# Four graph layers on eight cores: row minima of the attention scores taken from the transposed scores by one block-transposing VectorE instruction

### What does this kernel compute?

```python
# layer 0 (stream "A" of the kernel)
logits = einsum('bhqd,bhkd->bhqk', q, k) / sqrt(DK)
logits = logits + log(clip(adj, 1e-8, None))[:, None, :, :]
attn = softmax(logits, axis=-1)
out = einsum('bhqk,bhkd->bhqd', attn, v)
# layer 2 (stream "B")
scores = einsum('bihd,bjhd->bhij', Q, K) / sqrt(hd)
soul_bias = a[:, :, None] + c[:, None, :] + b_g          # a = x @ w_g[:D], c = x @ w_g[D:]
scores = scores + (soul_bias + log(adjacency + 1e-9))[:, None, :, :]
attn = softmax(scores, axis=-1)
```

### What was edited?

The natural scores and their reduction bank by bank are dropped. `max` becomes one VectorE minimum over the four banks of transposed scores (128 x 2048), with `apply_transpose`: it turns 32x32 blocks and leaves, for each query, one minimum for each of the four blocks of 32 keys. `turn_shift` transposes those on TensorE, and `shift` now has two VectorE instructions: a minimum over the four blocks of keys, and the spreading product as before. The subtraction contracts over 16 rows in place of 4 or 8. In layer 2 the column terms and the row terms are both added to the transposed scores by one matmul for each bank before the minimum is taken; `move` is gone, the row and column terms are prepared by three GpSimd instructions (`cols`) in place of four ScalarE ones, and `turn_rows` has three ScalarE instructions in place of one. The scores of a group may lie in banks 0 to 3 or in banks 4 to 7, and hold all four from `scores_t` to `weigh`. Shift rows and row terms have one buffer where there were two. All five order lists are new, as is the order of the weight loads, and nine small matmuls that only filled TensorE's time (`WARM`) are gone.

```diff
-NATURAL_BANKS, TURNED_BANKS = (0, 1, 2, 3), (4, 5, 6, 7)
+SLOTS, BLOCK, MAXES = 16, 32, 1
@@ ORDER["tensor"], two groups of layer 0
-        (1, "scores", "A", 0, 0), (1, "scores", "A", 1, 0), (1, "scores", "A", 2, 0), (1, "scores", "A", 3, 0),
-        ...
-        (1, "scores_t", "A", 0, 4), (1, "scores_t", "A", 1, 4), (1, "scores_t", "A", 2, 4), (1, "scores_t", "A", 3, 4),
-        (1, "scores_t", "A", 4, 4),
+        (1, "scores_t", "A", 0, 0), (1, "scores_t", "A", 1, 0), (1, "scores_t", "A", 2, 0), (1, "scores_t", "A", 3, 0),
+        (1, "v", "0", 0, 4), (2, "k", "0", 0, 5), (0, "den", "A", 0, 7), (1, "turn_shift", "A", 0, 6),
+        (0, "bias_fold", "3", 0, 4), (0, "use", "A", 0, 5), (1, "shift_terms", "A", 0, 0),
+        ...
+        (2, "scores_t", "A", 0, 4), (2, "scores_t", "A", 1, 4), ...
@@
-WARM = {
-    (3, "turn_p", "3", 0): 2, (5, "mask", "3", 0): 2, (7, "mask", "3", 0): 2,
-    (6, "turn_p", "3", 0): 3,
-}
@@ the bank is free again when
-    if name == "scores":
-        return ("maxed_A", HALF * g + NATURAL_BANKS.index(b) + 1) if where == "A" else ("moved_ready_B", g + 1)
-    if name == "scores_t":
-        return f"weighed_{where}", HALF * g + TURNED_BANKS.index(b) + 1
+    if name in SCORE_STEPS:
+        return f"weighed_{where}", HALF * g + b % HALF + 1
@@ GpSimd
+                    elif name == "cols":
+                        ...
+                        pool.tensor_tensor(soul[:, :, :], v["B"][:, G.odd, :, DIM:WIDE],
+                                           soul_b.unsqueeze(1).broadcast_to([P, GROUP, 2]), ALU.add).then_inc(soul_ready, 1)
+                        ...
+                        pool.tensor_tensor(high.bitcast(F32R), exact, one[:, :].unsqueeze(2).broadcast_to([P, HALF, 2 * GROUP]),
+                                           ALU.mult).then_inc(soul_hi_ready, 1)
+                        ...
+                        pool.tensor_tensor(soul_cols[:, :, 2 * GROUP:4 * GROUP], exact, high, ALU.subtract
+                                           ).then_inc(soul_cols_ready, 1)
@@ ScalarE, v of layer 2
-                            if n == GROUP - 1:
-                                ...
-                                act.activation(soul[:, G.odd, :], v["B"][:, G.odd, :, DIM], ACT.Identity, ...)
-                                act.activation(c_cols[:, :, UNITS:UNITS + GROUP].bitcast(F32R), ..., ACT.Copy)
-                                for g in range(GROUP):
-                                    act.activation(c_cols[:, :, UNITS + GROUP + g], c_cols[:, :, UNITS + g], ACT.Identity, ...)
@@ ScalarE, turn_rows
-                        act.activation(c_rows[:, G.odd, :], bank[b][:, 0:P], ACT.Copy).then_inc(c_rows_ready, 1)
+                        act.activation(key_rows[:, :], bank[b][:, 0:P], ACT.Identity,
+                                       bias=minus_row_pick[:, 0:1], scale=row_pick[:, 1:2])
+                        for g in range(GROUP):
+                            last = act.activation(query_rows[:, g:UNITS:GROUP, :],
+                                                  bank[b][:, 0:P].unsqueeze(1).broadcast_to([P, UNITS // GROUP, P]),
+                                                  ACT.Identity, bias=minus_pick[:, 1, g:g + 1], scale=pick[:, 0, g:g + 1])
+                        last.then_inc(c_rows_ready, 1)
@@ VectorE
                     elif name == "max":
-                        dve.wait_ge(filled[NATURAL_BANKS[0]], fills.after(G, "scores", where, LAST_SCORES[where]))
-                        ...
-                        dve.tensor_reduce(to, bank[NATURAL_BANKS[n]].rearrange("p (u m) -> p u m", u=UNITS),
-                                          axis=AX.X, op=ALU.min).then_inc(maxed[where], 1)
-                    elif name == "move":
-                        ...
-                        for g in range(GROUP):
-                            last = dve.tensor_scalar(shift_cols["B"][:, :, of_g], banks[:, 0:HALF, of_g], ...)
+                        scores, scored = score_banks(where, G)
+                        dve.wait_ge(scored, ...)
+                        some = slice(n * HALF // MAXES, (n + 1) * HALF // MAXES)
+                        dve.tensor_reduce(shift_cols[where][:, some, 0:SLOTS], scores[:, some, :].rearrange("p r (c q) -> p r c q", q=BLOCK),
+                                          axis=AX.X, op=ALU.min, apply_transpose=True).then_inc(maxed[where], 1)
                     elif name == "shift":
                         dve.wait_ge(filled[b], fills.after(G, "turn_shift", where, 0))
+                        dve.tensor_reduce(low[where][:, :], bank[b][:, 0:P].rearrange("p (c q) -> p q c", q=BLOCK),
+                                          axis=AX.X, op=ALU.min).then_inc(lowered[where], 1)
                         ...
-                        dve.tensor_tensor(shift_rows[where][:, G.odd, :, :], bank[b][:, 0:P].unsqueeze(1).broadcast_to([P, UNITS, P]),
-                                          unit_mask[:, :].unsqueeze(2).broadcast_to([P, UNITS, P]), ALU.mult
+                        dve.tensor_tensor(shift_rows[where][:, :, :].rearrange("p u (c q) -> p (u c) q", q=BLOCK),
+                                          low[where][:, :].unsqueeze(1).broadcast_to([P, SLOTS, BLOCK]),
+                                          unit_mask[:, :].unsqueeze(2).broadcast_to([P, SLOTS, BLOCK]), ALU.mult
                                           ).then_inc(shift_ready[where], 1)
@@ TensorE
-            def scores(s, u, G):
-                ...
-                    last = pe.matmul(bank[NATURAL_BANKS[r]][:, cols(u)], qt[s][row_group(r), G.odd, half, cols(g)],
-                                     kt[s][row_group(r), G.odd, half, cols(g)], start=(s == "A" or u == 0),
-                                     stop=(s == "A"), skip_group_check=True)
             def column_terms(G):
                 pe.wait_ge(c_rows_ready, G.no + 1)
-                for g in range(GROUP):
-                    for r in range(HALF):
-                        last = pe.matmul(bank[NATURAL_BANKS[r]]..., minus_pick[part, g, :], c_rows[part, G.odd, :]..., ...)
+                for r in range(HALF):
+                    part = row_group(r, 4 * GROUP)
+                    last = pe.matmul(score_banks("B", G)[0][:, r, :], key_rows[part, :], query_rows[part, :, :],
+                                     start=False, stop=False, skip_group_check=True)
             def shift_terms(s, G):
                 pe.wait_ge(shift_ready[s], G.no + 1)
                 for r in range(HALF):
-                    part = row_group(r, UNITS if s == "A" else 2 * UNITS)
-                    last = pe.matmul(bank[TURNED_BANKS[r]][:, :], minus[part, :] if s == "A" else c_rows[part, G.odd, :],
-                                     shift_rows[s][part, G.odd, :, :], start=False, stop=True, skip_group_check=True)
+                    part = row_group(r, SLOTS)
+                    last = pe.matmul(score_banks(s, G)[0][:, r, :], minus[part, :], shift_rows[s][part, :, :],
+                                     start=False, stop=True, skip_group_check=True)
```

More of the change, by code:

```diff
@@ L294 @@
-WARM = {
-    (3, "turn_p", "3", 0): 2, (5, "mask", "3", 0): 2, (7, "mask", "3", 0): 2,
-    (6, "turn_p", "3", 0): 3,
[11 rows of a table added]
+        (0, "constant_products", "", 0, 1), (2, "den", "A", 0, 0), (3, "scores_t", "A", 0, 4),
[75 rows of a table added]
+    ],
+    "vector": [
+        (0, "turn_x", "0", 0), (0, "lo", "k0", 0), (0, "lo", "q0", 0), (0, "unit_mask", "", 0),
+        (0, "lo", "v0", 0), (0, "scale_bias", "q0", 0), (0, "max", "A", 0), (0, "shift", "A", 0),
+        (0, "out_bias", "", 0), (0, "weigh", "A", 0), (0, "weigh", "A", 1), (0, "weigh", "A", 2),
+        (0, "weigh", "A", 3), (1, "max", "A", 0), (0, "den", "A", 0), (1, "shift", "A", 0), (0, "lo", "o0", 0),
+        (1, "weigh", "A", 0), (1, "weigh", "A", 1), (0, "beta_col", "", 0), (0, "b1_col", "", 0),
+        (0, "offset_col", "", 0), (0, "pick", "", 0), (0, "scale", "A", 0), (1, "weigh", "A", 2),
[5 rows of a table added]
+        (0, "minus_pick", "", 0), (0, "score_constant", "3", 1), (3, "shift", "A", 0), (1, "out_proj", "0", 1),
+        (2, "scale", "A", 0), (3, "weigh", "A", 0), (0, "minus_gamma", "", 0), (3, "weigh", "A", 1),
+        (3, "weigh", "A", 2), (3, "weigh", "A", 3), (1, "norm", "", 0), (0, "turn_x", "1", 0),
+        (0, "lo", "f1", 0), (3, "den", "A", 0), (4, "max", "A", 0), (0, "lo", "qk1", 1),
+        (0, "score_constant", "1", 1), (0, "lo", "qk1", 0), (0, "lo", "v2", 0), (4, "shift", "A", 0),
+        (0, "row_pick", "", 0), (3, "scale", "A", 0), (0, "lo", "soul", 0), (1, "turn_x", "1", 0),
+        (4, "weigh", "A", 0), (4, "weigh", "A", 1), (4, "weigh", "A", 2), (4, "weigh", "A", 3),
+        (0, "mask", "1", 0), (0, "row_pick", "", 1), (4, "den", "A", 0), (5, "max", "A", 0),
+        (0, "leak", "1", 0), (5, "shift", "A", 0), (2, "out_proj", "0", 0), (0, "inv", "1", 0),
```

(202 more changed lines are left out.)

113 lines of the change are left out of this document (29 added, 84 removed), and 393 rows, old and new, of the table ORDER.

### What does the profiler show before the change?

How to read it: one execution, slowest core, us unless ns; L and a number is a source line. 1 busy time by engine, 2 the same in 40 slices (tenths; PEclk the granted TensorE clock), 3 DMA queues, 4 the chain that set the end, 5 groups by cost and what they waited for, 6 DMA issues and landing times.

```text
span 238.8 us, 8621 instructions; the slowest of 8 cores (234.3 to 238.8 us)
## 1 busy us (share of the span) xinstructions
PE 226.9 (95%) x3386; PEld 207.9 (87%) x3386; DVE 185.5 (78%) x411; ACT 164.3 (69%) x443; POOL 85.9 (36%) x110
## 2 busy tenths in 40 slices
PE   7999999998999999989999999999998999899973
PEld 7999998987998889879899999989887999788962
DVE  2167779966999799968699689778876778799863
ACT  4447545486574589895687979998957584866861
POOL 5030625255361553445012751702223525232430
PEclk9999999999999999999999999999999999999999
DMA  5990442172442001410301001001110110003022
GB/s 139 259 325 33 88 90 71 49 189 76 93 117 74 13 12 59 103 56 3 91 4 44 3 4 44 3 13 34 48 47 1 41 52 27 23 0 125 15 88 88
DMA packets 16567, 15.77 MB, mean 66 GB/s; under 512 B 1936, under 2 KB 12176, under 8 KB 16528
## 3 DMA queue, kind: packets, MB, share of 16 engines
q1 hardware_dynamic: 16528, 15.23, 22.9%
HBM read 9.20 MB, written 2.10 MB: 47 GB/s over the span
## 4 chain that ended last, share of the span: by engine, by line
PE 72%; DVE 8%; DMA 6%; SPq 5%; issue 4%; POOL 2%; ACT 1%; DVEq 0%; POOLq 0%; ACTq 0%
PE banks L1211 12%; PE banks L1212 10%; PE banks L1213 10%; PE banks L1437 6%; PE banks L1277 6%; PE banks L1304 5%; PE banks L1349 5%; PE banks L1332 4%; SPq L663 4%; DMA inv_wide_A<-inv_A 3%; PE banks L1446 2%; PE banks L1431 2%; DMA adj<-adj_dram 2%; PE banks L1425 2%; DVE weights_A L1116 2%
## 5 line engine op out<-in xcount | busy, mean ns | idle before, releaser
L811 ACT ACTIVATE banks<-banks 128x512 f32<-128x512 f32 x64 | 34.2, 585 | 18.0 <-PE banks L1314 17.7
L1088 DVE TENSOR_REDUCE shift_cols_A<-banks 128x4 f32<-128x512 f32 x32 | 20.1, 678 | 6.7 <-PE banks L1277 6.6
L1116 DVE SCALAR_TENSOR_TENSOR weights_B<-adj_t,banks 128x512 f32<-128x512 f32 x32 | 20.3, 682 | 5.4 <-ACT banks L811 5.4
L1116 DVE SCALAR_TENSOR_TENSOR weights_A<-adj_t,banks 128x512 f32<-128x512 f32 x32 | 20.2, 679 | 2.1 <-ACT banks L811 1.8
L1088 DVE TENSOR_REDUCE banks<-banks 128x4 f32<-128x512 f32 x32 | 20.2, 686 | 1.7 <-PE banks L1289 1.7
L734 POOL TENSOR_TENSOR xt_lo<-x_t,xt_hi 128x512 fp32r<-128x512 f32 x8 | 10.2, 1276 | 30.6 <-ACT xt_hi L840 30.6
L1211 PE MATMUL banks<-w_hi_v,xt_hi 128*128 128x256 f32 (+1 forms) x64 | 20.0, 312 | 0.0
L1211 PE MATMUL banks<-w_hi_f,xt_hi 128*128 128x258 f32 x64 | 19.7, 308 | 0.0
L1211 PE MATMUL banks<-xt_hi,w_hi_k 128*128 128x256 f32 x64 | 18.5, 289 | 0.9 <-DVE weights_A L1116 0.9
L1211 PE MATMUL banks<-xt_hi,w_hi_q 128*128 128x256 f32 x64 | 18.9, 296 | 0.0
L1212 PE MATMUL banks<-w_hi_v,xt_lo 128*128 128x256 f32 (+1 forms) x64 | 18.1, 284 | 0.0
(11 more groups left out here) (205 smaller groups left out, 747.9 us busy)
## 6 DMA issues: line engine op xcount, KB each, us to landing
scratch<-weights_dram SPq DMA_DIRECT2D x11, 256.0 KB, 5.8
x_t<-x_t_dram SPq DMA_DIRECT2D x8, 256.0 KB, 3.3
x_in<-x_dram SPq DMA_DIRECT2D x8, 256.0 KB, 4.1
inv_wide_A<-inv_A SPq DMA_DIRECT2D x32, 64.0 KB, 2.0
inv_wide_B<-inv_B SPq DMA_DIRECT2D x28, 64.0 KB, 1.9
out_dram<-scratch SPq DMA_DIRECT2D x7, 256.0 KB, 2.0
adj_t<-adj_t_dram SPq DMA_DIRECT2D x8, 128.0 KB, 6.0
adj<-adj_dram SPq DMA_DIRECT2D x8, 128.0 KB, 3.7
```

The costliest lines, as they stand in the source:

```text
L811: act.activation(bank[TURNED_BANKS[n]][:, :], bank[TURNED_BANKS[n]][:, :], ACT.Exp, scale=-1.0).then_inc(exped[where], 1)
L1088: dve.tensor_reduce(to, bank[NATURAL_BANKS[n]].rearrange("p (u m) -> p u m", u=UNITS), axis=AX.X, op=ALU.min).then_inc(maxed[where], 1)
L1116: dve.scalar_tensor_tensor(weights[where][:, n, :].rearrange(units, h=2), adj_t[:, G.late, :].unsqueeze(1).broadcast_to([P, 2, GROUP * P]) ...
```

### How fast was the old version?

| what | value |
|---|---|
| time, median of 3 runs | 240.34 us (240.03 to 240.99) |
| profiled execution, slowest core (core 0) | 238.8 us span |
| spans of the 8 cores | 234.3 to 238.8 us |
| granted TensorE clock, core 0 | 1.000 (0.996 to 1.000 on the eight) |
| VectorE busy | 185.5 us (78%), 411 instructions |
| ScalarE busy | 164.3 us (69%), 443 instructions |
| GpSimd busy | 85.9 us (36%), 110 instructions |
| DMA, q1 | 15.23 MB, 22.9% of 16 engines' span |

### What was expected?

TensorE, busy for 95% of the span, was taken to bound the kernel: 240.3 - 14.7 = 225.6 us, plus 3 to 4 us of new waits, gave a forecast of 229 us, range 224.5 to 235.

### Faster or slower?

Change in run time: -1.2%.

| | before | changed |
|---|---|---|
| time, median of 4 runs | 240.34 us | 237.20 us (237.16 to 238.25) |
| ratio of the times, 95% interval | | 0.9875 (0.9847 to 0.9903) |
| profiled spans of the 8 cores | 234.3 to 238.8 us, mean 237.1 | 230.9 to 235.0 us, mean 232.7 |
| granted TensorE clock of the 8 cores | 0.996 to 1.000 | 0.976 to 0.991 |

The change gained 3.1 us (1.3%), where 11.3 us were forecast; 237.2 us lies outside the range of 224.5 to 235 us. Some executions of such a program fall into a slower state, in which one die shows a lower granted clock; the ratios here, and the microseconds worked out from them, are of the other executions.

What follows compares the result with a forecast made beforehand.

Steps and rivals of the forecast that it cites:

- TensorE bounds the kernel, it is busy for 95% of the span, so what counts is how much of its stream goes away.: Whole kernel: TensorE sets the time, with 12 us idle mostly at the ends; stream removed, less returning waits, gives the gain.
- The term removed, 16 blocks of 0.92 us, 14.7 us.: Natural-score matmuls on TensorE: one block of 32 dropped for each of 16 group-layers, 14.7 us less.
- I expect 3 to 4 us of new waits.: TensorE, mainly at the start and near the end: 3 to 4 us given back as waits.
- the bank-holding chain of the four-bank minimum: Each group: four banks held from minimum to weighing, serial chain about 5 us before the first exponential; reason for new waits.
- a minimum at half pace: VectorE: transposing minimum takes 4.6 us each, adding 37 us; VectorE then bounds at about 244 us; chance of slower 0.08.
- the same pace: VectorE: transposing minimum reads as fast as the plain one, about 2.3 us for four banks, 37 us for 16.
- VectorE near 184 us: VectorE's busy time stays near 184 us, about 80% of a shorter span; `move` saves 3.8 us, `shift` adds about 5.

### Why was the prediction wrong?

The main cause of the measured outcome: the kernel was not paced by TensorE's stream alone, but by that stream and the dependences on the other engines together, at about the same pace, so that a shorter stream turned mostly into waits. With the natural-score matmuls of the kernel before cut down alone, about 10 us less of TensorE's stream, the time did not move (ratio 0.9991, 0.9951 to 1.0031): the time between TensorE's other steps grew by 10.0 us, and TensorE's share of the chain of work that ended last fell from 71 to 84% of the span to 48 to 58%, while VectorE's rose from 4 to 10% to 15 to 20%. Half clock can account for 2.4 us of it at most. The whole change takes out 14.7 us and gains 3.1 us (ratio 0.9875, 0.9847 to 0.9903). Point by point:

- **"TensorE bounds the kernel, it is busy for 95% of the span, so what counts is how much of its stream goes away." This step failed.** The busy time overstates how full the stream is. In an unbroken run of projections the matmuls start 0.12 us apart, but each is drawn 0.28 us long, so that a pause of up to 0.16 us after each leaves no idle time in the record. The changed kernel shows it: 14.7 us of matmuls went, but the busy time fell by 9.3 us (226.9 to 217.6 us on the slowest core, and from 226.0 to 216.0 us on average). Timed from the first matmul of a step to the first of the next, the steps other than the natural scores took 12 us longer in sum, and the growth lies between the steps, not inside them. The page "Perfetto Trace Analysis" of the Trainium skill, in "Identifying the Most-Contended Engine", says that matmul busy time is a poor measure of how near a kernel is to the engine's limit, because matmuls are pipelined. These two kernels agree: the changed one is still 93% busy in the record with steps that take 12 us longer.
- **The term removed, 16 blocks of 0.92 us, 14.7 us.** This was right: the blocks are gone, and counted with the waits inside and just behind them they had held TensorE for 16.4 us. The sum left out the nine small filler matmuls that the diff takes away as well, 2.6 us of the stream with the waits behind them.
- **"I expect 3 to 4 us of new waits." This is the term that was mis-sized:** 14.7 - 3.1 = 11.6 us came back. Two parts of it can be told apart.
  - *The clock, about 2 us, which the prediction did not see at all.* The diff also takes away nine filler matmuls (small ones whose result nobody reads), and TensorE's waits near the end grew (2.32 us before the transposes of group 6, layer 3). The granted clock then fell from 1.00 to 0.50 (2.4 to 1.2 GHz) for 3.4 us at 210 to 214 us on seven cores, and again at 224 to 228 us on all eight, where the kernel before has no such stretch until its last matmuls. With 18 fillers at the new waits the clock stayed at 1.00 there and the ratio went from 0.9875 to 0.9787 (2.1 us; intervals that overlap a little); the end stretch, from the last subtraction on, went from 23.4 to 21.8 us. With only its nine fillers taken out, the kernel before became 1.7 us slower. With these nine put back at their old places, the changed kernel gained nothing (0.9895), and five cores kept a stretch at half clock. The page "TensorE: Matmul & The Clock Gate" of the Trainium skill, Part 1, says that the throttled state is the default and activity releases it, and lists two states, half and full rate. The traces agree: 1.00 and 0.50 are the only levels they hold.
  - *Waits and pauses for other engines, the rest, about 9.5 us.* They are spread over the kernel: from the first matmul to the last subtraction 4.7 us were gained, and after it nothing, 23.1 us before and 23.4 after, although TensorE has fewer steps there (22 for 27). The record names a releaser only where TensorE stands idle. That idle time rose from 7.4 to 12.7 us (means of 8 cores), by 3.3 us for VectorE and by 1.7 us for ScalarE; the rest lies in pauses too short to show, and that they are waits for the same engines is inferred. The prediction looked for the new waits at the start and near the end.
- **The minimum as the culprit.** The prediction gave the bank-holding chain of the four-bank minimum as the reason for its 3 to 4 us, and a minimum at half pace as the way to a slower kernel. Both fell. The instruction took 2.30 us, less than four plain minima (0.68 to 0.69 us each, or 2.5 us by the 0.63 us of the union; the forecast of 2.3 us for "the same pace" was under what its own row gives, and came out). With it cut to 0.70 us, 27 us less of VectorE, the time was 0.9861 of before, against 0.9875 with the full one: no difference within the intervals. The banks are held 11.3 us where they were held 6.0 us, but that too is unchanged with the short minimum; it follows from where the subtraction stands in TensorE's list. What the longer hold costs in itself was not tried apart.
- **VectorE near 184 us** was 189.0 us: the spreading product took 0.94 and 0.76 us (layers 0 and 2) in place of 0.69, and the leak steps of layers 1 and 3 took 0.64 and 0.75 us in place of 0.49 and 0.41. Why these grew was not tried.

That the stream still matters in the other direction was measured, too: 13.6 us of fillers put in front of the transposed scores cost 10.5 us. So the two limits lie close together: adding work to TensorE costs most of its length, taking work away gives little.

Two things stay open. Since the old order gained nothing from a shorter stream and the changed kernel gained 3.1 us, some of the gain probably comes from the new orders and banks; these were not tried apart. And which chain of dependences takes over was not isolated: with the natural scores cut alone, the share of VectorE in the last chain grew most; in the changed kernel its minimum was ruled out; and ScalarE, GpSimd and the transfers were not tried.

### What carries over to other kernels?

Before pricing a shorter TensorE stream, do not take its busy share for a proof that it alone sets the pace: where the other engines' chains only just fit the old pace, a saving comes back as pauses between TensorE's steps. Timing the steps from start to start shows such pauses, and the share of each engine in the chain that ended last shows who takes over. The cheapest test is to cut the matmuls alone, in the old order, and look at the time. And when work leaves TensorE, look again at the granted clock just behind its longest waits: here, fillers placed for the old order did not serve the new one.

### What did the runs show of the hardware?

A block-transposing minimum over 128 x 2048 float32 in PSUM took 2.30 us, and 0.70 us over 128 x 512: the short one costs what the plain minimum does, 0.68 to 0.69 us for 128 x 512, and the long one less than four of them. Three thin stretches of TensorE (busy 0.52 of 3.3 us, 1.89 of 3.7, 2.13 of 4.0) were each followed by 3.4 us at half clock, in which the eight matmuls of a mix step are drawn 2.04 us long against 1.13 us at full clock; a fourth (1.95 of 3.7 us, on another core) was not. Cores that run the same program differed by 4.1 us in the changed kernel's profile (230.9 to 235.0 us), and the slowest one sets the time.
